# The incoming graph's transposes one slot later, and the output stored in two halves

## What was changed

For graphs from 2 on, E_hT and E_take are put two ticks later, E_e and E_bias one tick. A tick is rounded up to a slot: for even g, E_hT, E_take and E_e go one slot on and E_bias stays; for odd g the same. The store of a graph's output is cut into two halves of four row tiles, each issued when its half has been added; the counts waited for are doubled.

```diff
@@ Plan.entry
-        self.put("E_hT", g, self.later(s, 6))
+
+        self.put("E_hT", g, self.later(s, 8 if g > 1 else 6))
         self.put("sta_hi", (0, g), max(self.later(s, 6), free), last)
         self.put("sta_lo", (0, g), max(self.later(s, 7), free), last)
-        self.put("E_take", g, self.later(s, 8))
-        self.put("E_e", g, self.later(s, 10))
-        self.put("E_bias", g, self.later(s, 11))
+        self.put("E_take", g, self.later(s, 10 if g > 1 else 8))
+        self.put("E_e", g, self.later(s, 11 if g > 1 else 10))
+        self.put("E_bias", g, self.later(s, 12 if g > 1 else 11))
@@ block.sync
                 if what == "out":
-                    for h in range(2):
+                    for h, ts, _ in HALVES:
                         sp.wait_ge(stage_read[h], stage_nth["O_out", g] + 1)
-                    sp.dma_start(rows(out, g), x1_sb[g % 4][:, :, :]).then_inc(out_done[g % 4], 16)
+                        sp.dma_start(rows(out, g)[:, ts, :], x1_sb[g % 4][:, ts, :]).then_inc(out_done[g % 4], 16)
             for g in range(B - 4, B):
-                sp.wait_ge(out_done[g % 4], 16 * (g // 4 + 1))
+                sp.wait_ge(out_done[g % 4], 32 * (g // 4 + 1))
@@ block.vector, E_bias
                     if g >= 4:
-                        dve.wait_ge(out_done[g % 4], 16 * (g // 4))
+                        dve.wait_ge(out_done[g % 4], 32 * (g // 4))
```

## The program it belongs to

```python
h = relu(layernorm(x))
# phase 0: neighbour sum over adj, then a linear layer
deg = adj.sum(-1)[:, :, None]
s = einsum('bid,bij->bjd', h, adj) / deg
x = x + relu(concat([h, s], -1) @ W.T + b)
h = relu(layernorm(x))
# phases 1, 2, 3: three convolutions
for i, (W, b) in enumerate(params):
    h = h @ W + b
    nh = h / maximum(norm(h), EPS)
    cos = einsum('bij,bkj->bik', nh, nh)
    h = einsum('bpq,bqc->bpc', adj * cos, h)
    if i < 2:
        h = relu(h)
out = x + h
```

## Baseline

| | |
|---|---|
| time, median of 3 | 812.39 us (811.15 to 815.7) |
| the profiled execution | 812.34 us, span 810.5 us |
| granted TensorE clock, mean | 0.984 of full |
| TensorE busy | 754.6 us (93%) |
| VectorE busy | 561.7 us (69%) |
| ScalarE busy | 510.0 us (63%) |
| GpSimd busy | 578.7 us (71%) |
| chain that ended last | TensorE 71%, VectorE 12%, ScalarE 10%, issue 5% |

### One profiled run, no edit

The page is one execution under the profiler, slowest core; times in us unless marked ns, Lnnn a source line. Parts: engine busy times, 40 slices in busy tenths (PEclk is TensorE's granted clock), DMA queues, the critical chain, the costliest instruction groups (busy, mean ns, idle before and its releaser), DMA issues.

```text
span 810.5 us, 11770 instructions
## 1 busy us (share of the span) xinstructions
PE 754.6 (93%) x3712; PEld 616.7 (76%) x3712; DVE 561.7 (69%) x1284; ACT 510.0 (63%) x1273; POOL 578.7 (71%) x452
## 2 busy tenths in 40 slices
PE   4958779999899999999899999999989999999997
PEld 3746668887688788888687788888778878888885
DVE  5756556778878666586968766676887856666654
ACT  6743546576785666577777555567677656565562
POOL 1206378893847789897464879988383888989986
PEclk9978999999999999999999999999999999999999
DMA  9980200004553360002643433000453320000001
GB/s 341 337 313 17 115 0 1 1 2 155 164 175 104 105 234 1 1 1 55 216 146 130 157 111 122 1 1 1 159 205 131 107 102 27 0 1 2 1 1 52
DMA packets 34254, 76.91 MB, mean 95 GB/s; under 512 B 1296, under 2 KB 17680, under 8 KB 34192
## 3 DMA queue, kind: packets, MB, share of 16 engines
q1 hardware_dynamic: 34192, 76.16, 27.1%
HBM read 71.96 MB, written 4.19 MB: 94 GB/s over the span
## 4 chain that ended last, share of the span: by engine, by line
PE 71%; DVE 12%; ACT 10%; issue 5%; POOL 1%; DMA 1%; ACTq 0%; DVEq 0%; POOLq 0%
PE gram L374 27%; PE ysum L396 22%; PE ysum L405 11%; PE stage L421 8%; PE stage L423 4%; DVE ew L479 2%; ACT mov_hi L642 2%; ACT squares L726 2%; ACT val L660 2%; DVE mov_lo L488 2%; ACT h_sb L660 1%; DVE x_sb L543 1%; DVE pair L512 1%; ACT yt L693 1%; DVE val L589 1%
## 5 line engine op out<-in xcount | busy, mean ns | idle before, releaser
L764 POOL TENSOR_TENSOR mov_lo<-ew,mov_hi 128x512 fp32r<-128x512 f32 x384 | 489.7, 1309 | 176.5 <-ACT mov_hi L642 161.0
L479 DVE SCALAR_TENSOR_TENSOR ew<-gram,rnorm,adjt_sb 128x512 f32<-128x512 f32 x384 | 267.6, 743 | 121.5 <-PE gram L374 105.6
L642 ACT ACTIVATE mov_hi<-ew 128x512 fp32r<-128x512 f32 x384 | 225.1, 629 | 186.3 <-DVE ew L479 117.7
L396 PE MATMUL ysum<-mov_hi,sta_hi 128*128 128x512 f32 x512 | 173.6, 410 | 12.1 <-POOL sta_lo L776 6.5
L396 PE MATMUL ysum<-mov_hi,sta_lo 128*128 128x512 f32 x512 | 164.4, 392 | 0.0
L405 PE MATMUL ysum<-mov_lo,sta_hi 128*128 128x512 f32 x512 | 160.5, 395 | 3.8 <-DVE mov_lo L488 2.5
L374 PE MATMUL gram<-ht_lo,ht_hi 128*128 128x512 f32 x384 | 127.2, 392 | 0.0
L374 PE MATMUL gram<-ht_hi,ht_lo 128*128 128x512 f32 x384 | 124.3, 395 | 2.2 <-DVE ew L479 1.7
L374 PE MATMUL gram<-ht_hi 128*128 128x512 f32 x384 | 123.4, 393 | 0.0
L405 PEld LDWEIGHTS ysum<-mov_lo,sta_hi 128*128 128x128 f32 x512 | 95.3, 188 | 32.7 <-DVE mov_lo L488 6.9
L396 PEld LDWEIGHTS ysum<-mov_hi,sta_hi 128*128 128x128 f32 x512 | 90.7, 189 | 36.4 <-issue 22.3
(11 more groups left out here) (43 smaller groups left out, 636.0 us busy)
## 6 DMA issues: line engine op xcount, KB each, us to landing
adj_sb<-in_adj SPq DMA_DIRECT2D x32, 1024.0 KB, 5.2
adjt_sb<-in_adj_t SPq DMA_DIRECT2D x32, 1024.0 KB, 4.9
x_sb<-in_x SPq DMA_DIRECT2D x8, 512.0 KB, 6.3
out<-x_sb SPq DMA_DIRECT2D x8, 512.0 KB, 3.2
cst<-in_consts SPq DMA_DIRECT2D x1, 640.0 KB, 5.0
```

Of the source, the lines that this page charges most:

```text
L396: mm = nc.tensor.matmul(ysum[:, part], sta[:, q * P:(q + 1) * P], mov_hi[:, s % RING_HI, part], start=(q == 0 and sta is hi), stop=False)
L479: nc.vector.scalar_tensor_tensor(out=ew[:, c % RING_EW, cols], in0=gram[:, c % 2, cols], scalar=rnorm[plan.cos_index[f, g] % 4][:, q:q + 1 ...
L642: nc.scalar.activation(mov_hi[:, s % RING_HI, cols], ew[:, c % RING_EW, cols], ACT.Copy)\
L764: nc.gpsimd.tensor_tensor(mov_lo[:, s % RING_LO, cols], ew[:, c % RING_EW, cols], mov_hi[:, s % RING_HI, cols].bitcast(F32), ALU.subtract)\
```

## Timing with the edit

The edit cost 0.99% of the run time.

| | before | after |
|---|---|---|
| time, median (5 runs each) | 811.83 us | 821.02 us (818.85 to 821.16) |
| profiled execution, and its span | 812.34 us, 810.5 us | 821.02 us, 819.2 us |
| granted TensorE clock, mean | 0.984 | 0.979 |

The changed kernel is slower: ratio 1.0099, 95% interval 1.0072 to 1.0126. 821.02 us lies above the range that was given (810 to 819).

What follows compares the result with a forecast made beforehand. TensorE was taken to bound the kernel, 754.6 us busy in a span of 810.5. The sum was 812.4 + 6 (even graphs) - 3 (odd graphs) - 0.5 (store) = 815 us, range 810 to 819.

Steps and rivals of the forecast that it cites:

- The side: Whole kernel: slower than before, 815 us; slower by over 0.5% given 0.35, within 0.5% 0.50, faster by over 0.5% 0.15.
- the price of the even graphs: Graphs 2, 4, 6: incoming transposes wait until ht_lo has read the staging buffer; about 2 us each, plus 6 us together.
- The slot itself: Even graph's shared slot, from its last cosine matmul: ends after about 4.9 us instead of 1.4, about 1 us moved work.
- The end of the phase: Even graphs: later E_e holds back the bias add and next ew equally, so the about 2 us is not regained.
- The odd graphs: Graphs 3, 5, 7: transposes' wait for VectorE's second staging-buffer read goes, some may return at second normalisation; minus 2.5 to 3.5 us.
- The store: Last output store, 3.2 us to land: half as much data behind the last addition may save 0.5 us.
- The strongest way to the other side: Even graphs: other engines catch up during the wait, loss regained before the phase ends, only gains stay; 809 us.

## Afterwards

### Why the prediction was wrong

**The main cause.** The change makes the kernel 9.2 us slower (811.83 to 821.02 us) because for the even graphs 2, 4 and 6 it puts two groups of transposes that share the PSUM tensor `stage` into one slot: the row transposes of a convolution and those of the incoming graph. The second group has to wait until the first has been read by ScalarE and VectorE; TensorE runs its work in order and stands still for 2.5 us each time, though the sums of the next slot need nothing of `stage` (at graph 2 it is idle from 173.15 to 175.65). In the profiled execution the even graphs lose 11.5 us (2.67 + 4.36 + 4.45). With the even graphs put back alone the kernel took 808.77 us, 0.38% below the kernel before (812.31 us in the same series); with the even graphs' steps moved alone it took 822.68 us; with them moved one slot further, behind the reads, 807.29 us. So it is the shared slot that costs, and not that the steps come later.

**The side was right, the size was not.** The forecast was 815 us, from plus 6 for the even graphs, minus 3 for the odd ones and minus 0.5 for the store. What was measured, slower by over 0.5%, had a chance of only 0.35, and the range ended at 819, 2 us short.

**The step that failed: the price of the even graphs, "which leaves about 2 us ... Three graphs: plus 6 us".** The prediction named the wait behind the shared `stage` and priced it at about 2 us for each graph. That mechanism was right and the size was not: 11.5 us were measured in place of 6. Three things make the difference.

- *The granted clock was left out.* This is the largest part. Behind the idle time of graphs 4 and 6 the clock stood at 0.50 (1.2 instead of 2.4 GHz), and a pair of sum matmuls took 1.20 us instead of 0.71. With the wait filled by ten matmuls without use, the clock stayed at 1.00 and 3.1 us came back; the time was then 817.82 us, inside the range. From 130 us to its last 3 us the kernel before has no such fall, so the stretches in question gave no price for it. But nearer its start the trace showed one: TensorE was idle for 3.27 us up to 110.70, and behind that the clock stood at 0.50 and a pair of cosine matmuls took 1.05 us instead of 0.62. Behind an idle time of 1.68 us, up to 102.58, it stayed at 1.00. So a fall behind 2.5 us was open, and the sum put it at nothing without a reason. The Trainium skill, "TensorE: Matmul & The Clock Gate", section "What's actually happening", says that the throttled clock is the default and that activity lifts it; the two levels seen here, 0.50 and 1.00, agree with its two states.
- *The slot itself was sized nearly right.* It was forecast to become 3.1 us longer, a wait that goes away taken off, with about 1 us of it only moved work. Measured at graph 2, from its first sum matmul to that of the next slot, it grew by 3.3 us (169.51 to 173.51 before, 169.38 to 176.66 after), and three slots behind its start TensorE was 2.3 us further behind, against about 2 forecast.
- *The end of the phase adds 0.4 us.* The prediction saw that the later product with W (E_e) holds back VectorE's bias add and its next product of cosines and weights (ew), and concluded only that nothing is regained. VectorE had to wait for each half of E_e, and the last low part of the phase came late: TensorE's wait for GpSimd's mov_lo grew from 0.3 to 1.4 us in total.

Without the clock's falls the three even graphs cost 8.4 us (2.69 + 2.86 + 2.85 in the kernel with the filled wait).

**The odd graphs: right.** For them the wait of the transposes for VectorE's second read of `stage` was to go away: forecast minus 2.5 to 3.5 us, measured minus 2.58 (0.87 + 0.88 + 0.83). The three waits, 3.5 us in all, are gone. As forecast, some came back at the second normalisation: TensorE's waits for `val` grew from 16.7 to 18.1 us.

**The store: the direction right, the gain larger.** With half as much data behind the last addition, minus 0.5 us was forecast; measured was minus 0.93 from the start of the last slot to the end in the changed kernel, and 0.92 to 0.93 in the three other kernels that store in halves, against 0.00 in the one with the single store. The landing itself became 0.9 us shorter (3.2 to 2.3 us).

**The strongest way to the other side did not happen.** It was that other engines catch up during the wait, so that the loss is regained before the phase ends. They did not: after graph 2 the changed kernel stayed 3.4 us behind until the odd graph's gain, and nothing of it was regained later. TensorE was busy 93% of the span, which leaves little idle time to regain it from.

### What to carry to other kernels

When a step is moved in a schedule of slots, look for what else in its new slot uses the same PSUM buffer: on an engine that runs in order, a product that must wait for a read due one slot later stops everything behind it, here for 2.5 us. One slot further the same transposes cost nothing (807.29 us against 821.02), so try both neighbours of a bad place; the other order inside the slot was not tried. The Trainium skill, "Perfetto Trace Analysis", section "Matmuls", advises to rotate independent matmul groups through different PSUM banks so that the reading of one overlaps the next; the 2.5 us are what sharing cost here, and no run here tried a second buffer. And an idle gap on TensorE is not priced by its length alone: where the clock falls behind it, add the slower matmuls, here about 1.5 us for each fall.

### What the runs showed of the hardware that was not expected

The fall of the clock is not a fixed consequence of a gap. The same 2.5 us wait, with the same work around it, kept the clock at 1.00 at graph 2 and lost it at graphs 4 and 6 in the changed kernel; with the even graphs moved alone, the profiled execution lost it at graph 6 only. What decides it was not tested.

The halved store saved 0.93 us at the end of the program, although its last transfer still waits for the same last addition. From the end of that addition to the end of the span it was 3.7 us before (806.77 to 810.5) and 2.8 us after (816.40 to 819.2), and the landing, 0.9 us shorter (3.2 to 2.3), is nearly the whole of it.
